# Row maxima read two PSUM banks at a time, and later query projections made in an output bank

## The edit

The eight maximum tiles of a sub-block are made as four pairs, one pair in each step, the two tiles of a pair (the same 128 queries, the two halves of the keys) one right after the other in the two banks of the ring. One reduction of 1024 columns reads both banks and writes the maximum straight to `nmax`; the join is gone. In the last step of an even sub-block the pair comes after the outputs, elsewhere between the scores and the outputs. The query projections of units 3 to 7 are made in `ob[:, 0, :]`, not in the ring. Sub-block 0's maxima are made as before.

```diff
-        def ahead_tiles(s, k):
-            if s == 0 and k < 2:
-                return [(1, n) for n in ((2, 3, 4), (5, 6))[k]]
-            if k == 3:
-                return [(s + 2, n) for n in (0, 1) if s + 2 < SUBS]
-            return [(s + 1, n) for n in ((2, 3), (4, 5, 6), (7,))[k] if s + 1 < SUBS]
+        def ahead_pair(s, k):
+            s, n = (s + 2, 0) if k == 3 else (s + 1, 2 * k + 2)
+            return [(s, n), (s, n + 1)] if s < SUBS else []
...
+            if item[0] == "queries" and item[1] > 2:
+                return ob[:, 0, :]
             return ring[:, place[item] % 2, :]
... TensorE: what it waits for
+                if item[0] == "queries" and item[1] >= 2:
+                    if item[1] > 2:
+                        pe.wait_ge(o_kept, 2 * item[1] - 3)
+                    return
...
-                elif kind == "queries":
-                    pe.wait_ge(q_lo, rest[0])
                 elif kind == "max":
-                    pe.wait_ge(max_read, 2 * QT * rest[0] + rest[1] + 1)
+                    pe.wait_ge(max_read, maxima_read(rest[0], rest[1] // 2))
...
+                    if g % STEPS == 0 and s % 2 == 0 and 3 <= s // 2 + 1 < UNITS:
+                        pe.wait_ge(q_lo, s // 2 + 1)
... TensorE: the loop
+                if ahead_early(s, k):
+                    for item in ahead_pair(s, k):
+                        max_scores(*item)
                 if g == 0:
-                    for _ in range(2):
-                        max_scores(*ahead.pop(0))
                     for i in range(2):
                         scores(1, i)
-                if ahead and ahead_early(s, k):
-                    max_scores(*ahead.pop(0))
                 if g == LAG:
                     pe.wait_ge(v_lo, 1)
-                for i in range(2):
-                    if g >= LAG:
+                if g >= LAG:
+                    for i in range(2):
                         outputs(g - LAG, i)
-                    if ahead and (i == 1 or k != 0):
-                        max_scores(*ahead.pop(0))
-                while ahead:
-                    max_scores(*ahead.pop(0))
+                if not ahead_early(s, k):
+                    for item in ahead_pair(s, k):
+                        max_scores(*item)
... VectorE
-            def join_max(s):
-                dve.wait_ge(max_read, 2 * QT * (s + 1))
-                if s >= 2:
+            def reduce_pair(s, n):
+                t = n // 2
+                dve.wait_ge(ring_made, made["max", s, n + 1])
+                if t == 0 and s >= 2:
                     dve.wait_ge(max_row, max_rows(s - 1))
-                dve.tensor_reduce(nmax[:, s % 2, :], nmax2[:], AX.X, ALU.min).then_inc(max_done, 1)
+                dve.tensor_reduce(nmax[:, s % 2, t:t + 1], ring[:].rearrange("p a b -> p (a b)"), AX.X, ALU.max,
+                                  negate=True).then_inc(max_read, 1)
...
                     if ahead and ahead_early(s, k):
-                        reduce_max(*ahead.pop(0))
-                    if s + 1 < SUBS and k == 2:
-                        join_max(s + 1)
+                        reduce_pair(*ahead[0])
                     if 1 <= g <= G:
                         low(g - 1)
-                    for item in ahead:
-                        reduce_max(*item)
+                    if ahead and not ahead_early(s, k):
+                        reduce_pair(*ahead[0])
```

More of the change, by code:

```diff
@@ L235, in max_tile @@
             return (n % QT, n // QT) if s == 0 else (n // 2, n % 2)
-        ring_items = [("queries", 0), ("queries", 1), ("max", 1, 0), ("max", 1, 1)]
+        loop_items = [("queries", 0), ("queries", 1), ("max", 1, 0), ("max", 1, 1)]
         for s in range(SUBS + 1):
             for k in range(STEPS):
-                ring_items += [("max",) + item for item in ahead_tiles(s, k)]
+                loop_items += [("max",) + item for item in ahead_pair(s, k)]
                 for kind, at in (("queries", QUERIES_AT), ("project", PROJECT_AT), ("partial", PARTIAL_AT),
@@ L244, in build_program @@
                     if (s, k) in at:
-                        ring_items.append((kind, at[s, k]))
+                        loop_items.append((kind, at[s, k]))
+        ring_items = [item for item in loop_items if item[0] != "queries" or item[1] < 2]
         place = {item: n for n, item in enumerate(ring_items)}
@@ L253, in build_program, with maxima_read @@
                 counted.append(("queries", item[1]))
-        counted += [item for item in ring_items[4:] if item[0] in ("queries", "max", "project")]
+        counted += [item for item in loop_items[4:] if item[0] in ("queries", "max", "project")]
         made = {item: n + 1 for n, item in enumerate(counted)}
+        def maxima_read(s, pair):
+            return FIRST_MAXIMA + QT * (s - 1) + pair + 1
         def ring_bank(item):
@@ L345, in max_to_row @@
             def max_to_row(s):
-                sp.wait_ge(max_done, s + 1)
+                if s == 0:
+                    sp.wait_ge(max_done, 1)
+                else:
+                    sp.wait_ge(max_read, maxima_read(s, QT - 1))
                 row = sub_queries(qb, slice(KD, KD + 1), s).bitcast(F32)
@@ L883, in _ @@
                 s, k = g // STEPS, g % STEPS
-                ahead = ahead_tiles(s, k)
                 if g < G and g != 1:
@@ L1080, in z_low, with reduce_first_max, join_first_max @@
                 lo(zl[:, start:start + length], z_bank[p][:, 0:length], zh[:, start:start + length], z_lo)
-            def reduce_max(s, n):
-                item = ("max", s, n)
+            def reduce_first_max(n):
+                item = ("max", 0, n)
                 dve.wait_ge(ring_made, made[item])
-                if n == 0 and s >= 1:
-                    dve.wait_ge(max_done, s)
-                t, j = max_tile(s, n)
+                t, j = max_tile(0, n)
                 dve.tensor_reduce(nmax2[:, t, j:j + 1], ring_bank(item), AX.X, ALU.max,
                                   negate=True).then_inc(max_read, 1)
-            def join_max(s):
-                dve.wait_ge(max_read, 2 * QT * (s + 1))
-                if s >= 2:
+            def join_first_max():
+                dve.wait_ge(max_read, FIRST_MAXIMA)
+                dve.tensor_reduce(nmax[:, 0, :], nmax2[:], AX.X, ALU.min).then_inc(max_done, 1)
+            def reduce_pair(s, n):
+                t = n // 2
+                dve.wait_ge(ring_made, made["max", s, n + 1])
+                if t == 0 and s >= 2:
                     dve.wait_ge(max_row, max_rows(s - 1))
-                dve.tensor_reduce(nmax[:, s % 2, :], nmax2[:], AX.X, ALU.min).then_inc(max_done, 1)
+                dve.tensor_reduce(nmax[:, s % 2, t:t + 1], ring[:].rearrange("p a b -> p (a b)"), AX.X, ALU.max,
+                                  negate=True).then_inc(max_read, 1)
             def low(g):
@@ L1143, in _ @@
             for n in range(FIRST_MAXIMA):
-                reduce_max(0, n)
-            join_max(0)
+                reduce_first_max(n)
+            join_first_max()
             first_queries_low(0)
             first_queries_low(1)
-            reduce_max(1, 0)
-            reduce_max(1, 1)
+            reduce_pair(1, 0)
             def finished_low(c):
@@ L1177, in _ @@
                     g = s * STEPS + k
-                    ahead = ahead_tiles(s, k)
+                    ahead = ahead_pair(s, k)
                     if ahead and ahead_early(s, k):
-                        reduce_max(*ahead.pop(0))
-                    if s + 1 < SUBS and k == 2:
-                        join_max(s + 1)
+                        reduce_pair(*ahead[0])
                     if 1 <= g <= G:
                         low(g - 1)
-                    for item in ahead:
-                        reduce_max(*item)
+                    if ahead and not ahead_early(s, k):
+                        reduce_pair(*ahead[0])
                     if (s, k) == (0, 1):
```

## The program it belongs to

```python
# layer 0, x: (8, 512, 32, 32); _gn: group norm in 32 groups
rx = _gn(x).reshape(B, C, -1).transpose(0, 2, 1)
q = jnp.einsum('bnd,hkd->bnhk', rx, query_proj)      # 8 heads of 64
k = jnp.einsum('bmd,dk->bmk', rx, key_proj)
attn = jax.nn.softmax(jnp.einsum('bnhk,bmk->bnhm', q, k), axis=-1)
v = jnp.einsum('bmd,dv->bmv', rx, value_proj)
o = jnp.einsum('bnhm,bmv->bnhv', attn, v)
x = x + jnp.einsum('bnhv,dhv->bnd', o, out_proj).reshape(x.shape)
# layer 1: x = x + conv3x3(_gn(x), first_factor, core_tensor, last_factor) + bias
```

## The kernel as it stood

| | |
|---|---|
| time, median of 3 runs | 297.54 us (296.76 to 297.60) |
| the profiled execution's own time | 298.85 us |
| its span, slowest core (core 5) | 297.1 us |
| spans of the eight cores | 295.1 to 297.1 us |
| TensorE (PE) busy | 279.1 us, 94% of the span |
| VectorE (DVE) busy | 219.2 us, 74% |
| ScalarE (ACT) busy | 171.1 us, 58% |
| GpSimd (POOL) busy | 134.3 us, 45% |
| chain that ended last | PE 68%, DMA 12%, DVE 10% |

### Profiler output for the unedited kernel

The page is one execution under the profiler, slowest core; times in us unless marked ns, Lnnn a source line. Parts: engine busy times, 40 slices in busy tenths (PEclk is TensorE's granted clock), DMA queues, the critical chain, the costliest instruction groups (busy, mean ns, idle before and its releaser), DMA issues.

```text
span 297.1 us, 3666 instructions; the slowest of 8 cores (295.1 to 297.1 us)
## 1 busy us (share of the span) xinstructions
PE 279.1 (94%) x1225; PEld 227.9 (77%) x1225; DVE 219.2 (74%) x359; ACT 171.1 (58%) x208; POOL 134.3 (45%) x122
## 2 busy tenths in 40 slices
PE   7798989999996999899999989999999999989994
PEld 5576868878885888688778868888888788767894
DVE  1998799888775667986888698689675949585153
ACT  1476667776674567675857667674544886123001
POOL 5493386855524354533743455363224496031001
PEclk9799999999999899999999999999999999999999
DMA  7970400050004000500311051032101010000034
GB/s 189 305 257 2 95 13 0 5 124 4 14 7 119 18 1 3 125 18 1 89 39 18 1 124 21 1 77 47 20 1 18 1 21 1 0 0 2 0 141 143
DMA packets 14371, 15.35 MB, mean 52 GB/s; under 512 B 7952, under 2 KB 8976, under 8 KB 14224
## 3 DMA queue, kind: packets, MB, share of 16 engines
q1 hardware_dynamic: 14080, 14.85, 20.3%
q10 hardware_dynamic: 272, 0.26, 0.3%
HBM read 7.41 MB, written 2.13 MB: 32 GB/s over the span
## 4 chain that ended last, share of the span: by engine, by line
PE 68%; DMA 12%; DVE 10%; SPq 3%; issue 3%; ACT 1%; DVEq 0%; ACTq 0%
PE ring L744 8%; PE ob L781 7%; PE ob L777 7%; PE ob L778 7%; PE st L755 7%; PE st L762 7%; DMA bounce<-rect 5%; DMA qa<-qs 5%; PE ring L277 4%; PE ring L278 4%; PE ring L279 4%; DMA x<-x 2%; SPq L358 2%; DVE pl L1013 1%; DVE kvql L1057 1%
## 5 line engine op out<-in xcount | busy, mean ns | idle before, releaser
L492 POOL TENSOR_TENSOR pl<-pf,ph 128x512 fp32r<-128x512 f32 x64 | 86.4, 1350 | 108.7 <-ACT ph L621 108.5
L1088 DVE TENSOR_REDUCE nmax<-ring 128x1 f32<-128x512 f32 x120 | 80.7, 684 | 22.4 <-PE ring L744 21.7
L621 ACT ACTIVATE ph<-st 128x1024 fp32r<-128x1024 f32 x64 | 65.7, 1027 | 45.5 <-PE ob L781 45.5
L618 ACT ACTIVATE pf<-st 128x1024 f32<-128x1024 f32 x64 | 65.8, 1028 | 17.3 <-PE st L762 13.7
L1013 DVE TENSOR_TENSOR pl<-pf,ph 128x512 fp32r<-128x512 f32 x64 | 63.2, 989 | 0.9 <-ACT ph L621 0.5
L744 PE MATMUL ring<-ka,qa 128*128 128x512 f32 x120 | 49.4, 415 | 6.7 <-DMA qa<-qs 6.0
L755 PE MATMUL st<-qa,ka 128*128 128x512 f32 x128 | 51.5, 402 | 0.0
L762 PE MATMUL st<-qb,kb 65*128 65x512 f32 x128 | 51.4, 401 | 0.0
L781 PE MATMUL ob<-pl,v 128*128 128x512 f32 x128 | 50.5, 394 | 0.4 <-DVE pl L1013 0.4
L777 PE MATMUL ob<-ph,v 128*128 128x512 f32 x128 | 50.8, 397 | 0.0
L778 PE MATMUL ob<-ph,v 128*128 128x512 f32 x128 | 50.3, 393 | 0.0
(11 more groups left out here) (198 smaller groups left out, 374.9 us busy)
## 6 DMA issues: line engine op xcount, KB each, us to landing
qa<-qs SPq DMA_DIRECT2D x28, 128.0 KB, 3.0
x<-x SPq DMA_DIRECT2D x4, 512.0 KB, 7.0
qb<-qs SPq DMA_DIRECT2D x14, 128.0 KB, 2.4
rbc<-bounce SPq DMA_DIRECT2D x14, 128.0 KB, 3.3
out<-x SPq DMA_DIRECT2D x7, 256.0 KB, 2.2
wo_raw<-out_w SPq DMA_DIRECT2D x1, 1024.0 KB, 16.9
pf<-query_w SPq DMA_DIRECT2D x1, 768.0 KB, 11.7
core_raw<-core_w SPq DMA_DIRECT2D x1, 576.0 KB, 13.9
```

The lines of the kernel that those rows point to most:

```text
L492: pool.tensor_tensor(pl[:, g % 2, cols], pf[:, g % 2, cols], ph[:, g % 2, cols].bitcast(F32), ALU.subtract).then_inc(low_pool, 1)
L618: act.activation(pf[:, g % 2, :], scores, ACT.Exp).then_inc(exp_full, 1)
L621: act.activation(ph[:, g % 2, :], scores, ACT.Exp).then_inc(exp_hi, 1)
L1088: dve.tensor_reduce(nmax2[:, t, j:j + 1], ring_bank(item), AX.X, ALU.max, negate=True).then_inc(max_read, 1)
```

## Expected

TensorE was taken to bound the loop. Losses of 1.4 us (four query waits), 1.8 us (sub-blocks 0, 2, 12) and 0.4 us (first steps), less 0.3 us gains, made 3.3 us; forecast 300.6 us, range 297.0 to 303.4.

## On the chip

Run time went up by 1.9%.

| | before | after |
|---|---|---|
| time, median | 297.38 us (4 runs, 296.76 to 297.60) | 302.52 us (4 runs, 302.14 to 303.84) |
| ratio, 95% interval | | 1.0191 (1.0154 to 1.0228) |
| the profiled execution's own time | 298.85 us | 302.78 us |
| its span, slowest core | 297.1 us | 301.1 us (core 3) |
| TensorE busy | 279.1 us | 284.3 us |

The change made the kernel 5.14 us slower, although VectorE does 19 us less work. The next lines are from the page of after, its costliest groups, and answer to the earlier trace rows; the last is the weight load of a maximum tile.

The account below looks back on a forecast made before the run.

Parts of the forecast that it names:

- faster case: At the four query waits VectorE is not late, the long read hides, 0.7 us each stays gained: 295.5 us; faster 0.17.
- The main cause: Both banks held until the long read ends; next pair about 0.93 us later, against a 1.22 us read plus 0.15.
- VectorE saves little, and off the path: Longer read and no join save about 0.8 us of VectorE a sub-block, nearly all off the path.
- The turns at the end of even sub-blocks: At the four query waits VectorE starts the read late, the next pair is 0.35 us late: 1.4 us in all.
- The offset that was counted on: The four query waits shrink by 0.7 us as three matmuls move ahead of them; already in the 0.35 us each.
- The crowded first steps and sub-block 0: The two crowded first steps lose 0.4 us; sub-block 0, without a query wait, loses about 0.6 us.
- Sub-blocks 2 and 12: At their ends, without a query wait, the pairs lie too close and lose about 0.6 us each.
- gains of all kinds: Gains elsewhere in the kernel, about 0.3 us.

## Review

### Why the forecast had the direction and the cause right and the loss too small

The measured outcome: 302.52 us against a forecast of 300.6 us (range 297.0 to 303.4), a loss of 5.14 us against 3.1. The forecast's terms add to 3.3 us, which on the 297.54 us that it started from gives 300.8 and not 300.6; and the 295.5 us of its faster case is 0.8 us more than 297.54 less four times 0.7. Neither changes the account. In what follows (7,0) is the first step of sub-block 7; times of a stretch are medians of the eight cores, and before is its second profile unless said otherwise.

**The main cause.** The two banks that hold maximum tiles are now filled together and both held until one read of 1.22 us ends. At ten places the next pair comes only four score matmuls, 0.93 us, later, and TensorE, which bounds the loop, stands: its waits for the maxima rose from between 0.8 and 1.7 us a core to between 4.7 and 7.0 us, and every stop costs another 0.22 us of restart. That this is the cause was shown four ways. Seven pairs made three matmuls later brought 302.5 down to 298.95 us; each bank read and released by itself, to 298.91; both together, to 295.76, below before (0.9958 of it, 0.9921 to 0.9994); and a read of half the columns with everything else kept, to 294.54, though that takes work off VectorE too. The query projections moved to the output bank alone left the time at 297.33 us, the same as before within its interval.

**VectorE saves little, and off the path.** Right. The long read was estimated at 1.22 us from the join (0.16 us for 8 columns) and the short read (0.684 us for 512), and measured 1.224 us. VectorE's busy time fell by 19 us and the kernel got slower. The Trainium skill, "VectorE: DVE Perf Modes", in the section on the TRN2 errata, gives 120 cycles plus one a column at 0.96 GHz for a source in PSUM. By that the estimate is 1.19 us and 0.66 us for these reads, 3% and 4% under the 1.224 and 0.684 us of the traces, which decide.

**The turns at the end of even sub-blocks.** The forecast said that the pair in the last step of an even sub-block and the next one lie too close, and that VectorE comes late to the read where the queries are waited for. The mechanism was right, and so were the places: in after, TensorE waits at (5,0), (7,0), (9,0) and (11,0). Also right was that VectorE would arrive late. On core 3 the pair is made by 123.91 us and the read starts at 124.94, since `onorm` (a multiplication on VectorE) took 1.57 us instead of the 0.68 it takes in odd sub-blocks, while GpSimd made its low part. The Trainium skill, "SBUF — State Buffer", in the section on the two sides of SBUF, calls the port pair of VectorE and GpSimd an exclusive lock, the loser of which waits for the whole of the other's instruction; the trace agrees, as GpSimd's ends at 123.87 and `onorm` at 124.42, 0.55 us later. In the eight profiles `onorm` started inside a GpSimd instruction 322 times and ended 0.54 to 0.55 us behind that instruction every time; the other 574 times it took 0.67 to 0.69 us. The 0.89 us that it takes longer are of the size of the 0.98 us by which a wait of 1.35 us exceeds the 0.37 us where VectorE is free. That they cause it is argued and not shown: no run took the meeting away, and before has it at (6,3), (8,3) and (10,3) as well (after at (4,3) too). The size was too small: four times 0.35 = 1.4 us was forecast, and 2.38 us measured over these four turns, each from the last step of an even sub-block to the second of the next (29.84 against 27.46 us).

**The offset that was counted on.** About half of that miss lies here. The forecast took the query waits from one profile, 1.1 to 2.5 us each on its slowest core, and let 0.7 us of each come back as three matmuls moved ahead of them. A second profile of the unchanged kernel had a median of 2.2 us for all of them on a core, where the first had 3.8. Against the first profile the four turns cost 1.83 us (29.84 against 28.01), against the second 2.38: so 0.55 us of the 0.98 us missed come with the profile that the forecast was read from. The other 0.43 us are put down to VectorE's lateness, which no run measured by itself: a pair that finds its queries present meets a VectorE that is still behind, and the waits at (7,0), (9,0) and (11,0) reached 1.36 us, where the forecast had the next pair 0.35 us late. Over the whole stretch from (3,1) to (11,1) the first profile shows a loss of only 0.76 us (107.46 against 106.70), the second 2.08.

**The crowded first steps and sub-block 0.** Forecast 0.4 + 0.6 = 1.0 us, measured 1.43 us. There are three turnarounds in a row and one more at (1,0), at 0.76 us each, less the waits that before had there too, 0.55 us at (0,1) and 0.44 us at (0,3), with their restarts.

**Sub-blocks 2 and 12.** Forecast 0.6 us each, and near: the turn from 2 took 6.36 us against 5.69, the turn from 12 took 9.18 against 8.30. The whole stretch around 2 still became 0.26 us shorter (23.04 against 23.30), as the steps (1,1) to (2,2) take 0.93 us less. Most of that is at (1,2) and (2,2), 2.83 and 3.16 us in before, where the same step of the sub-blocks behind takes 2.55; TensorE waited 0.22 us for a maximum at (2,2). In after the steps (1,1) to (2,2) all take 2.78 us. The forecast had allowed 0.3 us for gains of all kinds. The stretch around 12 is 0.17 us longer; the turn of 12 falls at (13,0), in the next stretch.

**What wasn't in the sum.** Behind (13,0) the loss was 1.89 us, against 0.6 forecast for sub-block 12. Besides the turn at (13,0), the output projections and the second norm's small matmuls take their turn in the same ring and wait for the long read. By steps, (13,0) lost 0.89 us, (13,1) and (13,2) 0.25, (13,3) 0.20, (14,0) 0.23, (14,1) and (14,2) 0.18, and (14,3) 0.14. The timeline of after, core 5:

```profile
206.13 0.73 PE L753 MATMUL ring<-ka,qa 128*128 128x512 f32 x2 [0.37 <-DVE nmax L1105]
...
206.91 1.22 DVE L1105 TENSOR_REDUCE nmax<-ring 128x1 fp32r<-128x1024 f32 x1 [0.15 <-PE ring L753]
...
207.84 0.39 PE L792 MATMUL ob<-pl,v 128*128 128x512 f32 x1
208.18 0.50 PE L281 MATMUL ring<-kvqh,oth 128*128 128x512 f32 x1
208.52 0.39 PE L282 MATMUL ring<-kvqh,otl 128*128 128x512 f32 x1
```

The read ends at 208.13, the projection's first matmul follows at 208.18, 0.34 us after the last output matmul instead of 0.23, and the next comes 0.34 us later again: some 0.2 us at this projection. Reading the banks one by one gave back 1.36 of the 1.89 us.

So the sizes were off in both directions: the turns and the part behind (13,0) cost 2.3 us more than forecast and the first steps with sub-block 0 another 0.4, while the steps (1,1) to (2,2) gave back 0.6 us more. That these cancel in part is luck.

### What to carry to other kernels

Two buffers read by one instruction are one buffer: merging two reads saves the fixed cost of one (0.14 us here), and takes away the overlap of one being filled while the other is read. Before that, measure on the engine that bounds the loop how much work lies between two fills at the tightest place, and compare it with the read plus whatever the reading engine has queued ahead of it. And when a wait on a DMA enters a sum, look at it in more than one execution: these had a median of 3.8 us a core in one profile and 2.2 us in the next, and on one core 6.0 and 1.4 us.

### What the runs showed of the hardware

- After a wait, TensorE lost more than the wait: the first score matmul behind a pair started 0.69 us after it when the pair had stalled, and 0.47 us when not, at a granted clock of 1.00.
- Two maximum tiles in a row, whose weight loads take 0.31 us each against 0.23 us from one matmul to the next, did not slow TensorE: pair to next matmul is 0.47 us, twice 0.23.
- A VectorE multiplication of 64x512 with two inputs in SBUF that started inside a GpSimd subtraction ended 0.54 to 0.55 us behind it, 322 times out of 322 in the eight profiles, and took 1.53 to 1.81 us; the other 574 times it took 0.67 to 0.69 us.
- The waits for the spread queries in the unchanged kernel were 2.7 to 6.0 us a core in one profiled execution and 1.3 to 4.2 us in another.
